# Latent attention: low queries ahead of the half quotient, and rope as one product and one addition

### What is the reference?

```python
kv_rope = kv_c * cos[None] + _rotate_half(kv_c) * sin[None]
q_r = jnp.einsum('bshq,hqr->bhsr', q_big, W_qr)
k_r = jnp.einsum('bld,hdr->bhlr', kv_rope, W_kr)
scores = jnp.einsum('bhsr,bhlr->bhsl', q_r, k_r)
attn = jax.nn.softmax(scores, axis=-1)
ctx_c = jnp.einsum('bhsl,bld->bhsd', attn, kv_rope)
```

### Which lines change?

For odd quads VectorE computes the low part of the first round ahead of the first half of the quotient; for even quads the order stays. The host lays the latents out as rows of 128, each row followed by its two halves swapped, and the cosine and sine tables as one table of the same form. GpSimd then multiplies once at full width and adds the two halves of the product, where it did three products and an addition. The DMA of one batch's latents carries twice the bytes.

```diff
@@ make_rope
-    rope_t = ctx.enter_context(nc.sbuf_tensor("rope_t", [P, 2, 7, DC], F32))
+    rope_t = ctx.enter_context(nc.sbuf_tensor("rope_t", [P, 7, 2 * DC], F32))
...
-        ta, tb = rope_t[:, 0, 0:n, :], rope_t[:, 1, 0:n, :]
-        c, s = cosN[:, k0:k1, :], sinN[:, k0:k1, :]
-        pool.tensor_tensor(ta, raw[:, k0:k1, :], c, ALU.mult).then_inc(s_prod, 1)
-        pool.tensor_tensor(tb[:, :, 0:H], raw[:, k0:k1, H:DC], s[:, :, 0:H], ALU.mult).then_inc(s_prod, 1)
-        pool.tensor_tensor(tb[:, :, H:DC], raw[:, k0:k1, 0:H], s[:, :, H:DC], ALU.mult).then_inc(s_prod, 1)
-        pool.wait_ge(s_prod, (b * 2 + u) * 3 + 3)
-        pool.tensor_tensor(KV[bk % 4][:, k0:k1, :], ta, tb, ALU.add).then_inc(s_rope, 1)
+        both = rope_t[:, 0:n, :]
+        pool.tensor_tensor(both, raw[:, k0:k1, :], table[:, k0:k1, :], ALU.mult).then_inc(s_prod, 1)
+        pool.wait_ge(s_prod, b * 2 + u + 1)
+        pool.tensor_tensor(KV[bk % 4][:, k0:k1, :], both[:, :, 0:DC], both[:, :, DC:2 * DC], ALU.add).then_inc(s_rope, 1)
         pool.wait_ge(s_rope, b * 2 + u + 1)
@@ latent_attention, VectorE
-                        if done:
+                        if done and not qt % 2:
                             quotient(*done, (0,))
                         if todo:
                             misc(R0 + 2 * u, *todo[0], psM)
+                        if done and qt % 2:
+                            quotient(*done, (0,))
                         if ahead:
                             maxima(u + 2, 0, 2)
@@ perceiver
-            cosN, sinN = s1("cosN", [P, KT, DC]), s1("sinN", [P, KT, DC])
-            raw = s1("raw", [P, KT, DC])
+            table = s1("rope_table", [P, KT, 2 * DC])
+            raw = s1("raw", [P, KT, 2 * DC])
...
-                    sp.dma_start(cosN[:], src["cosN"]).then_inc(s_tab, 16)
-                    sp.dma_start(sinN[:], src["sinN"]).then_inc(s_tab, 16)
+                    sp.dma_start(table[:], src["rope_table"]).then_inc(s_tab, 16)
@@ layouts
-    cosN, sinN = rope_tables()
-    d = {"x": a["x"].reshape(TOK, HID), "ctx": a["ctx_512"], "cosN": cosN, "sinN": sinN}
+    swapped = np.concatenate([a["ctx_512"][..., DC // 2:], a["ctx_512"][..., :DC // 2]], axis=-1)
+    d = {"x": a["x"].reshape(TOK, HID), "ctx": np.concatenate([a["ctx_512"], swapped], axis=-1),
+         "rope_table": np.concatenate(rope_tables(), axis=-1)}
```

More of the change, by code:

```diff
@@ L180, with make_rope @@
 PIECES = ((0, 6), (6, KT))
-def make_rope(nc, sems, ctx, raw, s_raw, cosN, sinN, KV):
-    rope_t = ctx.enter_context(nc.sbuf_tensor("rope_t", [P, 2, 7, DC], F32))
+def make_rope(nc, sems, ctx, raw, s_raw, table, KV):
+    rope_t = ctx.enter_context(nc.sbuf_tensor("rope_t", [P, 7, 2 * DC], F32))
     s_rope = sems("rope")
     s_prod = sems("rope_products")
-    H = DC // 2
     def piece(pool, b, bk, u):
@@ L1666, in perceiver @@
             s_tab = sems("rope_tables")
-            rope, s_rope = make_rope(nc, sems, ctx, raw, s_raw, cosN, sinN, KV)
+            rope, s_rope = make_rope(nc, sems, ctx, raw, s_raw, table, KV)
             with ExitStack() as wctx:
@@ L1695, in loads @@
                         sp.dma_start(w[n][:], src[n]).then_inc(s_w[n], 16)
-                    sp.wait_ge(s_tab, 32)
+                    sp.wait_ge(s_tab, 16)
                 layernorm(nc, sems, "ln0", X, ident, (xnT,), loads=loads, x_load=s_x)
```

### Where does the old version spend its time?

How to read it: one execution, slowest core, us unless ns; L and a number is a source line. 1 busy time by engine, 2 the same in 40 slices (tenths; PEclk the granted TensorE clock), 3 DMA queues, 4 the chain that set the end, 5 groups by cost and what they waited for, 6 DMA issues and landing times. The chain is left out here.

```text
span 1548.8 us, 21250 instructions
## 1 busy us (share of the span) xinstructions
PE 1335.0 (86%) x7128; PEld 985.7 (64%) x7128; DVE 915.1 (59%) x1676; ACT 701.7 (45%) x1318; POOL 917.5 (59%) x620
## 2 busy tenths in 40 slices
PE   6699999999999999886748999976836479999998
PEld 5477777776777776563336888852422348888886
DVE  4777777776777777327964333356768943333333
ACT  1477776676777676301223333323326133333332
POOL 2199999999999999906214555527301025555553
PEclk8799999999999999987969999988977669999999
DMA  8000000000000000000003334310000023443441
GB/s 261 11 10 14 12 12 12 12 12 13 12 12 12 11 12 1 0 14 14 1 32 97 107 107 119 109 38 0 1 28 0 0 79 106 116 116 101 114 119 55
DMA packets 48991, 73.67 MB, mean 48 GB/s; under 512 B 29629, under 2 KB 31933, under 8 KB 48481
## 3 DMA queue, kind: packets, MB, share of 16 engines
q1 hardware_dynamic: 48896, 72.47, 16.5%
HBM read 71.07 MB, written 1.38 MB: 47 GB/s over the span
## 5 line engine op out<-in xcount | busy, mean ns | idle before, releaser
L712 DVE TENSOR_REDUCE la_nm<-la_psS 128x1 f32<-128x400 f32 (+1 forms) x512 | 287.7, 573 | 73.5 <-PE la_psS L466 48.6
L543 POOL TENSOR_TENSOR la_PS<-la_PS,la_PT 128x1024 f32<-128x1024 f32 x128 | 302.8, 2366 | 14.5 <-POOL la_PS L543 0.5
L651 ACT ACTIVATE la_PT<-la_psE 128x512 f32<-128x512 f32 x384 | 228.0, 599 | 169.7 <-PE la_psE L490 154.3
L1264 POOL TENSOR_TENSOR f_hlo<-f_h,f_hhi 128x512 fp32r<-128x512 f32 x116 | 149.7, 1290 | 249.0 <-ACT f_hhi L1412 249.0
L1468 DVE TENSOR_TENSOR f_t<-f_psU,f_cw 128x512 f32<-128x512 f32 x116 | 80.2, 691 | 299.2 <-PE f_psU L1296 299.1
L466 PE MATMUL la_psS<-la_KThi,la_Q 128*128 128x400 f32 (+1 forms) x512 | 177.8, 370 | 22.7 <-DVE la_Q L703 20.9
L1412 ACT ACTIVATE f_hhi<-f_h 128x512 fp32r<-128x512 f32 x116 | 73.3, 632 | 273.3 <-DVE f_h L1473 273.3
L502 PE MATMUL la_psV<-la_PT,KV 128*64 128x256 f32 x1536 | 184.5, 383 | 0.0
L489 PE MATMUL la_psE<-la_Q,la_KThi 128*128 128x512 f32 (+1 forms) x416 | 168.3, 405 | 2.0 <-issue 2.0
L490 PE MATMUL la_psE<-la_Qm,la_KTlo 128*128 128x512 f32 (+1 forms) x416 | 165.1, 397 | 0.0
L502 PEld LDWEIGHTS la_psV<-la_PT,KV 128*64 128x64 f32 x1536 | 105.0, 137 | 62.4 <-issue 16.1
(11 more groups left out here) (310 smaller groups left out, 2580.1 us busy)
## 6 DMA issues: line engine op xcount, KB each, us to landing
f_cw<-f_combine SPq DMA_DIRECT2D x88, 256.0 KB, 3.9
f_Wraw<-in_f_stream SPq DMA_DIRECT2D x58, 384.0 KB, 4.5
raw<-in_ctx SPq DMA_DIRECT2D x16, 384.0 KB
lw_wq<-in_wq SPq DMA_DIRECT2D x1, 2048.0 KB, 18.2
lw_wo<-in_woT SPq DMA_DIRECT2D x1, 2048.0 KB, 21.9
f_cw<-f_combine SPq DMA_DIRECT2D x4, 448.0 KB, 3.6
lw_wkcq<-in_wkcqT SPq DMA_DIRECT2D x1, 1536.0 KB, 13.0
f_cw<-f_combine SPq DMA_DIRECT2D x4, 384.0 KB, 3.8
```

The lines of the kernel that those rows point to most:

```text
L543: pool.tensor_tensor(s[:, 1:3, :], s[:, 1:3, :] if n else t[:, 0:2, :], t[:, 2 + 2 * n:4 + 2 * n, :], ALU.add).then_inc(s_add, 1)
L651: act.activation(weights_of(qt, kt), psE[kt % 3][0:rows(kt), :], ACT.Exp).then_inc(s_ex, 1)
L712: dve.tensor_reduce(nm[:, k, c:c + 1], psS[c % 2][:, 0:min(b, KEYS) - a], AX.X, ALU.max).then_inc(s_mx, 1)
L1264: pool.tensor_tensor(hlo[blk][:, :], h[blk][:, :], hhi[blk][:, :].bitcast(F32), ALU.subtract).then_inc(s_hlo, 1)
```

### How fast was the old version?

| | |
|---|---|
| median of 3 runs | 1547.86 us (1547.0 to 1549.3) |
| profiled execution | 1550.56 us, span 1548.8 us |
| busy over the span | TensorE 1335.0, VectorE 915.1, ScalarE 701.7, GpSimd 917.5 us |
| busy in 300 to 500 us of the span | TensorE 191.99, VectorE 148.46, ScalarE 136.38, GpSimd 191.27 us |
| granted TensorE clock, 300 to 500 us | 0.99 of full speed |
| DMA in the first fortieth of the span | 261 GB/s |

### What did the forecast say?

In the attention over the latents TensorE and GpSimd were both nearly full, with GpSimd setting the pace after the change. A gain of 11 us less 1.6 us for loading, net about 10, gave 1538 us, range 1530 to 1545.

### Faster or slower?

Change in run time: -0.44%.

The changed kernel took 1540.52 us (median of 5 runs, 1539.51 to 1541.31) where the kernel before took 1547.49 us (median of 5): a ratio of 0.9956, 95% interval 0.9944 to 0.9968. In a second series it took 1539.88 us against 1545.98 us, a ratio of 0.9969 (0.9957 to 0.9980). By these ratios the change saves 5 to 7 us.

A forecast was written before the change was run, and what follows sets the result against it.

The forecast's parts named there:

- neither part alone can bring its whole gain: Attention over the latents: TensorE and GpSimd both nearly full, 192.0 and 191.3 us busy of 200.
- The wait for the low queries: Attention: early scores wait for VectorE's low part; the new order saves about 1.1 us in 14 quads, 15 us at most.
- the second low part might come late by a tenth or two: Attention, VectorE: with the half quotient moved behind the first low part, the second may be late by a tenth or two.
- The pace of GpSimd: Attention: once TensorE's wait is gone, GpSimd sets the pace; counted as 0.8 us a pair of quads, 11 us.
- The saving of a rope piece: GpSimd's rope: a seven-tile piece falls from 3.63 to 3.26 us, 0.37 us less; 9 us over 14 pairs.
- The product of 896 elements: GpSimd's rope: the single full-width product should take about 2.11 us, an estimate.
- The later start: Load ahead of the weights: 0.41 MB more for the first batch's latents costs 1.6 us at 261 GB/s.
- The rival: GpSimd's rope: wide product and interleaved addition cost more, 28 pieces each 0.3 us longer; about 1557 us; chance of slower 0.05.

The follow-up runs named there:

- second trace: The changed kernel run again with no edit, for a second trace: 1539.88 us, ratio 0.9969 against the kernel before.

### Why was the prediction nearly right, and where it was off?

The prediction was 1538 us, 10 us faster; measured were 1540.52 us, 7 us faster, and 6 us faster in a second series.

**The main cause.** TensorE's chain and GpSimd's queue were equally long in the attention, and the change shortens both; the gain is what is left under the longer of the two. Measured over 14 pairs of quads (a quad is 8 heads of one batch): TensorE with GpSimd relieved of the rope's product took 515.3 us under the old order of VectorE's work (half quotient first) and 501.4 under the new one (low queries first, for odd quads). Where GpSimd holds TensorE back, it was 516.6 us with the old rope (the new order alone) and 509.0 with the shorter one (both parts). Without the change the longer of the two is GpSimd's 516.6, and the kernel before took 516.4; with the shorter rope alone it is TensorE's 515.3, and 514.9 were measured; with both parts it is GpSimd's 509.0. The prediction said that neither part alone can bring its whole gain. That was right, and stronger than it was put: the new order alone brought nothing (ratio 1.0002), and the rope alone 1.5 us in these pairs, which a later start of 1.3 us took back (1.0001).

**The wait for the low queries: right, but more than half hidden.** The prediction priced TensorE's wait for VectorE's low part at 15 us at most, from the waits of the kernel before. With GpSimd relieved, the order is worth 13.9 us (515.3 - 501.4). In the changed kernel 7.6 us of that (509.0 - 501.4) stay hidden, as TensorE's weight loads wait for the keys from GpSimd's rope in 9 of the K rounds, where they waited in 3 (100 to 600 us of the span). That the second low part might come late by a tenth or two was near: eight waits of at most 0.3 us are left, 2.0 us in all.

**The pace of GpSimd: right in kind, its term too large.** The prediction had GpSimd set the pace afterwards and yet counted 0.8 us a pair, 11 us, a figure between GpSimd's saving (0.65) and TensorE's (1.1). Measured were 7.4 us, 0.53 us a pair (516.4 - 509.0). This is the term that was mis-sized, by 3.6 us. Nor is the gain an even one. The pairs of quads, from the shift rows' starts in the timelines (us):

```
kernel              pairs 1-3   4-7      8       9-14
before                108.81   146.90   40.34   220.36
changed               106.11   146.14   38.00   218.77
order alone           107.24   148.50   38.02   222.81
rope alone            108.82   146.40   40.23   219.44
```

In the first three pairs TensorE has not yet caught up with GpSimd, and each gains 0.9 us from the order. The ten pairs behind them other than the eighth, most of them at GpSimd's pace in the changed kernel, together gain 2.4 us.

**The eighth pair: a term that was missing.** It gains 2.3 us, almost a third of the 7.4. In both kernels TensorE stands still in it for 2.0 us without a wait that the profile shows. In the kernel before, a wait of 1.16 us for the low queries ends some 5 us ahead of this pause (0.26 us in the changed one), and behind the pause the clock granted to TensorE falls. The first product behind the pause, and the 5 us from there (length; busy times of TensorE, its weight loads, VectorE, ScalarE and GpSimd; granted clock; DMA share, GB/s), before:

```profile
367.17 0.70 PE L489 MATMUL la_psE<-la_Q,la_KThi 128*128 128x512 f32 x1 [2.04 <-issue]
...
367.00:372.00 5.00, 4.83 (x15) 4.08 (x16) 2.10 (x4) 2.36 (x4) 4.84 (x6) 0.66 0.02 5
```

and in the changed kernel:

```profile
365.20 0.50 PE L485 MATMUL la_psE<-la_Q,la_KThi 128*128 128x512 f32 x1 [2.00 <-issue]
...
365.00:370.00 5.00, 4.75 (x21) 3.86 (x22) 3.21 (x6) 3.59 (x6) 4.84 (x4) 1.00 0.02 5
```

From 368 to 370 us the clock before is 0.50 of full speed, the lower of its two levels. All three traces with the old order show the fall (0.66 in these 5 us) and take 40.2 to 40.7 us for the pair; none of the five with the new order does (1.00, and 37.8 to 38.7 us). So this part of the gain goes with the order; what in it keeps the clock up was not tested.

**The saving of a rope piece: too large, as the durations were summed.** The prediction took 0.37 us off a seven-tile piece, 9 us over 14 pairs. The product of 896 elements took 2.125 us, as estimated (2.11). But of the three products before, the first two had each overlapped the next by 0.04 us, which a sum of durations does not show. One seven-tile piece in the changed kernel's timeline:

```profile
332.27 2.13 POOL L197 TENSOR_TENSOR rope_t<-raw,rope_table 128x896 f32<-128x896 f32 x1
334.48 1.14 POOL L199 TENSOR_TENSOR KV<-rope_t 128x448 f32<-128x448 f32 x1
335.86 2.35 POOL L539 TENSOR_TENSOR la_PS<-la_PT 128x1024 f32<-128x1024 f32 x1 [0.24 <-ACT la_PS L647]
```

and in the kernel before:

```profile
332.98 1.15 POOL L199 TENSOR_TENSOR rope_t<-raw,cosN 128x448 f32<-128x448 f32 x1
334.09 0.66 POOL L200 TENSOR_TENSOR rope_t<-raw,sinN 128x224 f32<-128x224 f32 x1
334.71 0.66 POOL L201 TENSOR_TENSOR rope_t<-raw,sinN 128x224 f32<-128x224 f32 x1
335.45 1.15 POOL L203 TENSOR_TENSOR KV<-rope_t 128x448 f32<-128x448 f32 x1
336.85 2.36 POOL L543 TENSOR_TENSOR la_PS<-la_PT 128x1024 f32<-128x1024 f32 x1 [0.24 <-POOL KV L203]
```

From the piece's start to the next addition it is 3.59 us, and 3.87 before: 0.28 us less, not the predicted 0.37. The wait of 0.08 us ahead of the addition is in both. Over a pair (0.27 for the six-tile piece) that makes 0.55 us, 7.7 us in 14 pairs; between the two kernels with the new order, which differ in the rope alone, 7.55 us were measured (516.57 - 509.02). That the gain over the kernel before is nearly the same, 7.4, is chance: before, TensorE's chain happened to be as long as GpSimd's. The Trainium skill, page "Perfetto Trace Analysis", section "GPSIMD Engine Instruction", says to time GpSimd by the start-to-start spacing of its instructions, not by the durations that a profile reports; this trace agrees, 0.28 against 0.37 us.

**The later start: too small.** The prediction counted the doubled latents of the first batch alone, 1.6 us. The second batch's stand ahead of the attention as well. With the latents loaded once, GpSimd's rope of the first batch began 1.4 us earlier and that of the second 2.7 us, and the first exponent product came at 71.00 us, with the doubled load at 73.43: 2.4 us. The shorter rope gives some of this back; against the kernel before (72.00 us) the start is 1.4 us later. So the 1.6 us came near the net cost by two omissions that nearly cancel.

**What the attention gained in all.** Of the 7.4 us in 14 pairs, 1.4 go to the later start. Another 1.05 us are lost between the first exponent product and the second quad, where the granted clock reaches full speed later (0.56 in 72 to 74 us and then 1.00 before; 0.50 up to 76 us and 0.64 in 76 to 78 us with the change), and 0.43 us behind the 14 pairs. That leaves 4.5 us, and 5.2 in the second trace. No run ties the 1.05 us to the change: with the new order alone, whose first product was not late, it was 1.2 us, and 0.2 us with the latents loaded once, where both parts are in.

**The rival** (slower, 1557 us, as the wide product and the interleaved addition might cost more for each element) did not come true: the addition took 1143 ns, where it took 1153.

**Where it was luck.** The medians fell by 7.0 and 6.1 us, the attention ended 4.5 and 5.2 us earlier. The rest lies within what the untouched layers vary by, 880.5 to 886.7 us; no experiment ties it to the change. So the forecast of 10 us was twice what the attention is shown to have gained, nearly a third of the gain in the pairs came from a clock that it did not count, and that the time came within 2.5 us of it is in part luck.

### What carries over to other kernels?

Where two engines are both busy for 96% of a stage, a wait of one of them is no measure of the gain: work out what each would need alone, and take the longer, before and after. The shorter rope and the new order each bought next to nothing until the other was there, so a change that shows no gain alone may still be half of one that does. On an engine whose queue never stops, take an operation's price from start to start, and count the bytes of every load that stands ahead of the first use. And look at each repeat of a stage besides the mean: here one pair of 14 held almost a third of the gain.

### What did the runs show of the hardware?

The layers behind the attention run the same instructions in every kernel, yet the two head attentions come in two lengths. In the kernel before (stretch and length; busy times of TensorE, its weight loads, VectorE, ScalarE and GpSimd; granted TensorE clock; DMA share, GB/s):

```profile
694.22:794.67 100.45, 65.65 (x248) 34.88 (x248) 83.22 (x129) 21.90 (x38) 40.94 (x34) 0.81 0.03 11
1034.73:1137.19 102.46, 71.77 (x568) 40.59 (x568) 69.16 (x113) 34.80 (x78) 43.92 (x32) 0.88 0.03 10
```

and in the changed kernel:

```profile
688.72:786.42 97.70, 63.86 (x248) 34.63 (x248) 83.36 (x129) 22.24 (x38) 40.96 (x34) 0.84 0.03 11
1027.21:1127.42 100.21, 69.43 (x568) 39.73 (x568) 69.19 (x113) 34.80 (x78) 43.93 (x32) 0.91 0.04 10
```

TensorE's busy time falls by 1.8 and 2.3 us with the higher mean clock, and the stages by 2.75 and 2.25 us. The second trace of the changed kernel had the long forms again (99.92 and 102.45 us; its granted clock was 0.85 and 0.88, so in the first of them the mean clock does not tell the two lengths apart), and the kernel with the order alone, no faster than before, the short ones (97.72 and 100.23). Such a 5 us swing is as large as the effect of this change, so a gain seen in one pair of spans has to be found in the stage that was changed.
